# First-group hidden tiles 2 and 3 transposed by DMA, reciprocal deviations by pairs of tiles, last output store on SyncE's queue, and a new instruction order

### Which function is being tuned?

```python
# x: (8, 2048, 1024); attention weights 1024 x 1024; INNER = 4096
xn = layernorm(x)                                # no scale, no bias, eps 1e-5
q, k, v = xn @ Wq.T + bq, xn @ Wk.T + bk, xn @ Wv.T + bv
s = q @ k.T / sqrt(1024)
p = softmax(s with all but the 32 largest of each row set to -inf)
x = x + (p @ v) @ Wo.T + bo

z = layernorm(x)
gate = silu(act_quant(z) @ weight_quant(w_gate).T)
up = act_quant(z) @ weight_quant(w_up).T
x = x + act_quant(gate * up) @ weight_quant(w_down).T
# act_quant(a): round(a * 127 / max|a| of the row), scaled back
# weight_quant(w): clip(round(w / mean|w|), -1, 1), scaled back
```

### What was edited?

1. Tiles 2 and 3 of the first group no longer go through `trans_k` on TensorE and `k_out` on ScalarE. SP issues four DMA transposes for them, between weight pieces 10 and 11 of gate and up.
2. GpSimd's `rstd1` works on two tiles at once: one addition and one power for a pair, where there were two of each; the product for the odd tile stays.
3. The two halves of the last tile's output are stored by SP instead of GpSimd.
4. The lists of all engines are ordered anew in layernorm, attention and the first group: transpositions of P in halves, rounded LN2 tiles, residual sums, weight passes and loads change places.

The core of the diff (of the new order, a part of each engine's list):

```diff
 PST_ORDER = (
     "x0 x1 x2 x3 x4 x5 x6 x7 x8 x9 x10 x11 x12 x13 x14 x15 p0 p1 p2 p3.0 m0 p3.1 p4 p5 p6 p7 r0 r1 p8 r2 "
-    "p9 r3 p10 r4 r5 p11 p12 p13 p14 p15 r6 r7 r8 r9 r10 r11 r12 r13 m1 r14 r15 k0 k1 k2 k3")
+    "p9 r3 r4 p10 p11.0 r5 p11.1 p12 p13 p14 p15 r6 r7 r8 r9 r10 r11 r12 m1 r13 r14 r15 k0 k1")
...
+N_KPE = 2
+
+
+def kt_uses(hh):
+
+    return sum(1 for j in range(2 * N_KPE, hh + 1) if j % 3 == hh % 3)
...
             def rstd1(t):
+
+                n = t // 2 + 1
                 e.wait_ge(v_bn, t + 1)
-                e.tensor_scalar(out=rstd[:, t:t + 1], in0=mv[:, t, 1:2], scalar1=EPS, scalar2=None,
-                                op0=ALU.add).then_inc(g_ve, 1)
-                e.wait_ge(g_ve, t + 1)
-                if t == 0:
+                e.tensor_scalar(out=rstd[:, t - 1:t + 1], in0=mv[:, t - 1:t + 1, 1], scalar1=EPS,
+                                scalar2=None, op0=ALU.add).then_inc(g_ve, 1)
+                e.wait_ge(g_ve, n)
+                if t == 1:
                     e.wait_ge(g_const, 2)
-                e.tensor_tensor(out=rstd[:, t:t + 1], in0=rstd[:, t:t + 1], in1=mhalf[:],
+                e.tensor_tensor(out=rstd[:, t - 1:t + 1], in0=rstd[:, t - 1:t + 1], in1=mhalf[:],
                                 op=ALU.pow).then_inc(g_rstd, 1)
...
+            stage_load(0)
+            stage_load(1)
+            ln1_xn(13)
+            stage_load(2)
             rstd1(15)
...
-            for c in range(NT):
-                for hf in range(2 if c == NT - 1 else 1):
...
+            for c in range(NT - 1):
+                e.wait_ge(v_y, c + 1)
+                e.dma_start(out=y_d[c * 128:(c + 1) * 128, :], in_=x2l[c % 2][:]
+                            ).then_inc(d_y[c % 2], 16)
...
-            def k_trans(g, cc):
-                for hf in range(2):
...
+            def k_trans(g, cc, hf):
+                hh = 2 * (4 * g + cc) + hf
+                e.wait_ge(v_kq, hh + 1)
+                if g:
                     e.wait_ge(p_dn, 4 * (g - 1) + cc + 1)
...
+                else:
+                    e.wait_ge(a_t, PST["r", 15, 0] + 1)
+                e.dma_start_transpose(out=k_fm[cc][:, 16 * hf:16 * hf + 16, :], in_=kq[hh % 3][:]
+                                      ).then_inc(d_kt[hh % 3], 16)
...
-            for i in range(7, 16):
+            for i in range(13, 16):
+                xd_load(i)
+            for i in range(7, 11):
+                gu_load(i)
+            k_trans(0, 2, 0)
+            k_trans(0, 2, 1)
+            k_trans(0, 3, 0)
+            k_trans(0, 3, 1)
+            for i in range(11, 16):
                 gu_load(i)
...
+            for hf in range(2):
+                e.wait_ge(v_y, NT + hf)
+                e.dma_start(out=y_d[S - 128:S, 512 * hf:512 * hf + 512],
+                            in_=x2l[1][:, 512 * hf:512 * hf + 512]).then_inc(d_yl, 16)
+            e.wait_ge(d_yl, 16 * 2)
...
             def down(g):
-                    if g >= 1:
+                    if c >= N_KPE:
                         for hh in (2 * c, 2 * c + 1):
-                            e.wait_ge(d_kt[hh % 3], 16 * ((hh - 8) // 3 + 1))
+                            e.wait_ge(d_kt[hh % 3], 16 * kt_uses(hh))
...
 # TensorE's list, attention
             scores(8)
+            scores(9)
+            trans_xq(0)
             attnv(4)
-            trans_xq(0)
-            scores(9)
             scores(10)
+            trans_xq(1)
             attnv(5)
-            scores(11, 0)
-            trans_xq(1)
-            scores(11, 1)
+            scores(11)
...
 # TensorE's list, first and second group
-            trans_k(0, 0)
-            trans_k(0, 1)
-            gateup(1, 0, 0)
-            gateup(1, 0, 1)
-            gate(1, 0, 2)
+            gateup(0, 7, 3)
+            trans_k(0, 0)
+            gateup(1, 0, 0)
+            trans_k(0, 1)
+            for cc in range(1, 4):
+                gateup(1, 0, cc)
             trans_k(0, 2)
-            up(1, 0, 2)
             trans_k(0, 3)
-            trans_k(1, 0)
-            gateup(1, 0, 3)
             gate(1, 1, 0)
-            for i in range(1, 4):
+            for i in range(4):
                 trans_k(1, i)
             up(1, 1, 0)
-            trans_k(2, 0)
-            trans_k(2, 1)
-            gate(1, 1, 1)
-            trans_k(2, 2)
-            up(1, 1, 1)
-            trans_k(2, 3)
-            trans_k(3, 0)
-            gateup(1, 1, 2)
-            trans_k(3, 1)
-            trans_k(3, 2)
-            gateup(1, 1, 3)
-            trans_k(3, 3)
+            for cc in range(1, 4):
+                gateup(1, 1, cc)
...
 # VectorE's list, layernorm
-            ln1_stats(0)
-            ln1_stats(1)
+            for i in range(4):
+                ln1_stats(i)
             ln1_xn(0)
-            ln1_stats(2)
-            ln1_stats(3)
+            ln1_stats(4)
+            ln1_stats(5)
             ln1_xn(2)
-            for i in range(4, 10):
+            for i in range(6, 9):
                 ln1_stats(i)
             ln1_xn(4)
```

More of the change, by code:

```diff
@@ L351, in dt_load @@
                             ).then_inc(d_dt[i], 16)
-            rstd1(0)
             rstd1(1)
+            rstd1(3)
             ln1_xn(1)
-            rstd1(2)
-            rstd1(3)
+            rstd1(5)
             ln1_xn(3)
-            for i in range(4, 10):
-                rstd1(i)
+            rstd1(7)
             ln1_xn(5)
+            rstd1(9)
             ln1_xn(7)
-            rstd1(10)
             wvo_load(0)
+            wvo_load(1)
             ln1_xn(9)
+            wvo_load(2)
             rstd1(11)
[L367 to L370, removed]
             wvo_load(3)
-            rstd1(14)
             wvo_load(4)
             ln1_xn(11)
+            for i in range(5, 8):
+                wvo_load(i)
+            rstd1(13)
+            stage_load(0)
+            stage_load(1)
+            ln1_xn(13)
+            stage_load(2)
             rstd1(15)
[L376 to L379, removed]
             ln1_xn(15)
-            for i in range(35):
+            for i in range(3, 35):
                 stage_load(i)
@@ L485, in _ @@
             rstd_2(6)
-            stage_load(73)
-            stage_load(74)
+            for i in range(73, 76):
+                stage_load(i)
             rstd_2(7)
             rstd_2(8)
-            stage_load(75)
             stage_load(76)
@@ L1038, in _ @@
             scores(8)
+            scores(9)
+            trans_xq(0)
             attnv(4)
-            trans_xq(0)
-            scores(9)
             scores(10)
+            trans_xq(1)
             attnv(5)
-            scores(11, 0)
-            trans_xq(1)
-            scores(11, 1)
+            scores(11)
             trans_p(8)
             attnv(6)
-            attnv(7)
             trans_xq(2)
             trans_p(9, 0)
-            qprime(3, 0)
+            attnv(7)
             trans_p(9, 1)
-            qprime(3, 1)
-            qprime(3, 2)
-            attnv(8)
+            for i in range(3):
+                qprime(3, i)
             trans_xq(3)
             qprime(3, 3)
-            trans_p(10)
-            for i in range(12, 15):
-                scores(i)
+            attnv(8)
+            scores(12)
+            scores(13)
+            trans_xq(4)
+            trans_p(10, 0)
             attnv(9)
-            trans_xq(4)
+            scores(14)
+            trans_p(10, 1)
+            trans_p(11, 0)
+            attnv(10)
             trans_xq(5)
-            trans_p(11)
-            attnv(10)
+            scores(15)
+            trans_p(11, 1)
             trans_p(12, 0)
-            scores(15)
             attnv(11)
             trans_p(12, 1)
+            trans_p(13)
             attnv(12)
-            trans_p(13)
             attnv(13)
@@ L1084, in _ @@
                 gateup(0, 2, cc)
-            gateup(0, 3, 0)
             trans_xq(6)
-            for cc in range(1, 4):
+            for cc in range(4):
                 gateup(0, 3, cc)
             gateup(0, 4, 0)
+            gateup(0, 4, 1)
             trans_xq(7)
+            gateup(0, 4, 2)
             trans_xq(8)
-            gateup(0, 4, 1)
-            gateup(0, 4, 2)
             trans_xq(9)
             gateup(0, 4, 3)
-            gate(0, 5, 0)
-            trans_xq(10)
-            up(0, 5, 0)
+            gateup(0, 5, 0)
             gateup(0, 5, 1)
             gate(0, 5, 2)
-            trans_xq(11)
+            trans_xq(10)
             up(0, 5, 2)
@@ L1385, in _ @@
             qprime(1, 2)
-            pt_out(1)
+            pt_out(1, 0)
+            abs_pass(9)
             qprime(1, 3)
-            abs_pass(9)
+            pt_out(1, 1)
             wprime(3)
@@ L1500, in _ @@
             qprime(3, 2)
+            xq_out(3)
+            softmax(10)
+            qprime(3, 3)
             ternary_pass(16)
[L1502 removed]
+            ternary_pass(17)
             ln2_center(4)
[L1504 to L1507 removed]
             scores(12, 0)
@@ L1513, in _ @@
```

(147 more changed lines are left out.)

258 lines of the change are left out of this document (102 added, 156 removed).

### Where does the old version spend its time?

The page is one execution under the profiler, slowest core; times in us unless marked ns, Lnnn a source line. Parts: engine busy times, 40 slices in busy tenths (PEclk is TensorE's granted clock), DMA queues, the critical chain, the costliest instruction groups (busy, mean ns, idle before and its releaser), DMA issues.

```text
span 1198.6 us, 16823 instructions; the slowest of 8 cores (1189.9 to 1198.6 us)
## 1 busy us (share of the span) xinstructions
PE 1135.3 (95%) x5832; PEld 526.5 (44%) x5832; DVE 625.7 (52%) x906; ACT 569.9 (48%) x561; POOL 256.3 (21%) x344
## 2 busy tenths in 40 slices
PE   5889999999999986998999899999999999999996
PEld 2544443345444443444445344444444444444442
DVE  3727999411599999458884244323335233443200
ACT  1446897844677866557999442502215012215000
POOL 0650111140555554112242441000000000000000
PEclk9789999999999998999999899999999999999998
DMA  9798667752988688879855876474212762214730
GB/s 279 234 198 258 208 215 245 249 173 105 292 275 303 237 294 287 287 272 313 282 179 151 298 265 218 110 164 113 71 71 57 161 170 71 71 36 94 157 101 35
DMA packets 104066, 227.62 MB, mean 190 GB/s; under 512 B 55856, under 2 KB 55856, under 8 KB 91696
## 3 DMA queue, kind: packets, MB, share of 16 engines
q0 software_dynamic: 25136, 138.47, 36.0%
q1 hardware_dynamic: 70688, 72.36, 21.5%
q10 hardware_dynamic: 8160, 15.73, 4.0%
HBM read 188.83 MB, written 29.36 MB: 182 GB/s over the span
## 4 chain that ended last, share of the span: by engine, by line
PE 73%; DVE 10%; issue 8%; DMA 5%; SPq 1%; POOL 1%; ACT 1%; DVEq 0%; POOLq 0%; ACTq 0%
PE psA L920 17%; PE psA L932 17%; PE psA L961 9%; PE psC L961 9%; PE psA L825 5%; PE psA L862 5%; PE psC L898 4%; DMA xs<-x 3%; PE psA L798 3%; PE psA L836 2%; DMA ut<-scr_tu 2%; DVE fh L1751 1%; DVE qinvx L1802 1%; PE psA L865 1%; PE psT L779 1%
## 5 line engine op out<-in xcount | busy, mean ns | idle before, releaser
L920 PE MATMUL psA<-gt,qx 128*128 128x512 fp8e4 x1024 | 244.9, 382 | 5.7 <-DMA ut<-scr_tu 5.7
L932 PE MATMUL psA<-ut,qx 128*128 128x512 fp8e4 x1024 | 242.6, 380 | 0.5 <-DVE h L1868 0.5
L1324 ACT ACTIVATE sg<-psA,sclg 128x512 f32<-128x512 f32 x128 | 87.7, 685 | 309.5 <-PE psA L920 309.1
L1868 DVE SCALAR_TENSOR_TENSOR h<-psA,sclu,sg 128x512 f32<-128x512 f32 x128 | 95.8, 750 | 224.7 <-PE psA L932 199.5
L920 PEld LDWEIGHTS psA<-gt,qx 128*128 128x128 bf16 x1024 | 100.1, 98 | 126.0 <-issue 10.3
L932 PEld LDWEIGHTS psA<-ut,qx 128*128 128x128 bf16 x1024 | 100.1, 98 | 121.6 <-issue 3.0
L825 PE MATMUL psA<-xn_fm,qx 128*128 128x512 bf16 x512 | 113.0, 379 | 2.8 <-ACT qx L1212 1.7
L961 PE MATMUL psC<-dt,k_fm 128*128 128x512 fp8e4 x512 | 111.2, 379 | 0.0
L961 PE MATMUL psA<-dt,k_fm 128*128 128x512 fp8e4 x512 | 111.2, 379 | 0.0
L333 POOL TENSOR_SCALAR stg<-stg,wm,wnm 128x2048 f32<-128x2048 f32 x48 | 101.2, 2112 | 38.1 <-DMA stg<-wd_r 12.3
L1238 ACT ACTIVATE stg<-stg 128x2048 f32<-128x2048 f32 x48 | 91.4, 1905 | 0.9 <-DMA stg<-wu_r 0.9
(11 more groups left out here) (153 smaller groups left out, 1263.0 us busy)
## 6 DMA issues: line engine op xcount, KB each, us to landing
stg<-wg_r POOLq DMA_DIRECT2D x32, 1024.0 KB, 7.9
stg<-wu_r POOLq DMA_DIRECT2D x32, 1024.0 KB, 7.4
stg<-wd_r POOLq DMA_DIRECT2D x32, 1024.0 KB, 8.8
gt<-scr_tg SPq DMA_DIRECT2D x17, 512.0 KB, 6.0
ut<-scr_tu SPq DMA_DIRECT2D x17, 512.0 KB, 9.7
xs<-x SPq DMA_DIRECT2D x16, 512.0 KB, 7.0
x2r<-x SPq DMA_DIRECT2D x16, 512.0 KB, 6.5
scr_x<-x2r SPq DMA_DIRECT2D x16, 512.0 KB, 5.9
```

Source lines behind the costliest of these rows:

```text
L920: mm = e.matmul(psA[cc % 2][:, 0:512], qx[:, c, ic, :], gt[i][:, ic * 512:(ic + 1) * 512], start=(ic == 0), stop=(ic == NE - 1))
L932: mm = e.matmul(psA[cc % 2][:, 512:1024], qx[:, c, ic, :], ut[i][:, ic * 512:(ic + 1) * 512], start=(ic == 0), stop=(ic == NE - 1))
L1324: e.activation(out=sg[cc % 2][:], in_=psA[cc % 2][:, 0:512], func=AF.Silu, bias=0.0, scale=sclg[:, c:c + 1]).then_inc(a_sg, 1)
L1868: e.scalar_tensor_tensor(out=h[cc][:, oc * 512:(oc + 1) * 512], in0=psA[cc % 2][:, 512:1024], scalar=sclu[:, c:c + 1], in1=sg[cc % 2][:], ...
```

### How long did it take before?

| What | Value |
|---|---|
| Time, three runs | median 1201.33 us (1201.33 to 1205.89) |
| The profiled execution, own time | 1200.2 us |
| Its span, slowest core | 1198.6 us (cores 1189.9 to 1198.6) |
| Granted TensorE clock, mean of the eight cores | 0.977 to 0.983 of full speed |
| Busy share of the span | TensorE 95%, VectorE 52%, ScalarE 48%, GpSimd 21% |
| Stretch 30 to 70 us | TensorE 34.34 of 40.00 us busy, granted clock 0.83, DMA share 0.82 |
| Stretch 450 to 500 us | TensorE 40.67 of 50.00 us busy, granted clock 0.87, DMA share 0.89 |
| Stretch 640 to 680 us | TensorE 35.21 of 40.00 us busy, granted clock 0.91, DMA share 0.85 |
| Last output store | VectorE's sum from 1187.32 for 0.75 us, GpSimd's issue from 1188.63 for 0.55 us |

### What was expected?

TensorE was taken to set the pace at the first group's hand-over, 618 to 673 us; 1201.3 - 3.8 - 2.5 - 0.8 - 0.9 = 1193.3 us, 8 times in 10 between 1184 and 1204.

### Did it help?

Slower: a run takes 1.2% more time than it did.

The changed kernel takes 1217.47 us (median of 6 runs, 1214.89 to 1221.22) against 1202.25 us before: a ratio of 1.0121, 95% interval 1.0101 to 1.0140, so it is 1.2% slower, where 1193.3 us was forecast. In some runs the cores of one die show a lower granted clock and the time is 1 to 14% longer; the medians here are over all runs, the ratios and their intervals over the others alone.

What follows compares the result with a forecast made beforehand.

Steps and rivals of the forecast that it cites:

- The wait that the transposes cause: First group's hand-over to the second: DMA transposes landing in 4.4 to 11.4 us; about 2.5 us return as longer weight wait.
- The relief of TensorE: First group, tiles 2 and 3: 64 transposes at 98 ns each leave TensorE's stream, 6.3 us.
- The net of 3.8 us: First group's hand-over: 6.3 us off TensorE's stream less about 2.5 us of longer weight wait.
- The way to end slower, 1208.1 us: Weight piece 11 comes 11.4 us late behind a transpose, reordered attention adds 5 us; chance of slower 0.11.
- The new order of attention, 0.9 us counted as a gain: Attention: the order shifts TensorE's 14.6 us of waits for VectorE's sums, VectorE's work stays the same; 0.9 us saved.
- Pairs of deviations, 2.5 us at the start: Start: halving GpSimd's small operations returns about a third of TensorE's 8.6 us wait for normalised tiles, 2.5 us.
- The last store by SP, 0.8 us: Kernel's end: SP's queue spares GpSimd's half microsecond of issue and some of its start, 0.8 us.

### Why was the prediction wrong?

**The main cause.** The changed kernel is 1.2% slower (1217.5 us against 1202.3) because a DMA transpose of quantised h meets the restart of the down weights' stream. The fourth of the new transposes is issued 0.3 us after the stream's first store; in the ten microseconds from 655 us on all DMA traffic crawls (74 to 94 GB/s, where the kernel before moves 235 to 333), the loads of gate and up weights land after 27 to 32 us in place of 9 to 13, and TensorE waits 21.7 us for them in one piece, 4.8 before. With each DMA transpose replaced by a plain copy of the same bytes in the same packets, the kernel took 1198.8 us: 18.4 us of the time belong to the transposes as transposes. With one of those copies issued into the stream as late as that transpose, 0.3 to 0.4 us after its first store, it still took 1199.4 us. The second cause is the new order of attention, 11 us; what the other parts gained, some 16 us, covers about half of the two.

**The wait that the transposes cause.** The forecast took 6.3 us off TensorE's stream and let 2.5 of them come back as a longer wait for gate and up weights. This is the step that failed: the wait grew from 4.8 to 21.7 us. The prediction priced the transposes by their landing in the kernel before, 4.4 to 11.4 us, which is measured in a part of the kernel where the weight stream is over, and took that price into a stretch where the DMA engines were already 0.85 busy. The landing of a transfer tells what it costs itself; here the cost fell on the others.

**The relief of TensorE.** The net of 3.8 us came near, since with copies the gain over the transpositions on TensorE is 4.3 us, but by luck: both parts were off and cancelled. Of the 64 transposes each was counted as its weight load of 98 ns. In the trace before, the first of a run of 16 starts 0.89 us ahead of the matmul that follows the run, so each takes 0.056 us; their weight loads, 16 x 98 ns or 1.57 us, must run beside other work. So 64 take 3.6 us and not 6.3 (start and length in us, line, operation, count):

```profile
650.03 1.06 PE L887 MATMUL psT<-eye_sb,kq 128*128 128x128 bf16 x16
650.92 1.89 PE L920 MATMUL psA<-gt,qx 128*128 128x512 fp8e4 x8
```

And with copies nothing came back: the wait for up weights is 4.1 us, with the transpositions on TensorE 4.2 (2.5 to 6.1 and 0.3 to 8.7 on the eight cores).

**Transposes alone and beside the stream.** In a quiet stretch, before the stream resumes, the first three transposes land in 4.3 to 6.6 us on the eight cores, copies of the same tiles in 4.1 to 7.1 us. The Trainium skill ("Advanced Engine Details and Errata", X-Bar Transpose) says that on trn2 a transposing DMA is as fast as a regular one: these numbers agree. Beside the stream its loads of 1 MB land after a median of 33.0 us with the transpose and 10.5 us with a late copy (14.6 to 33.8 and 8.4 to 10.5 on the eight cores). The Trainium skill's "DMA: Bandwidth & Descriptors" (Rules for kernel authors) says, where it tells how to keep transposes from corrupting one another, that a transpose next to ordinary DMAs needs nothing; it speaks of no time there, and in time such transposes cost 18.4 us here.

**The way to end slower, 1208.1 us.** The forecast's strongest way to lose was that SP, issuing in order, brings weight piece 11 late behind one slow transpose, with 5 us more of waits in attention. It named the right load and the wrong mechanism. SP issued that piece at 663.7 us, 3.6 us after its buffer came free at 660.1; it landed 32 us after that. On two other cores SP had finished issuing the transposes over 4 us before it issued the piece, and TensorE still waited 13.8 and 19.5 us in total. The 11.4 us taken as the worst case were a third of what the fourth transpose needed (33.6 us).

**The new order of attention, 0.9 us counted as a gain.** Wrong in sign, and the second cause; the 5 us allowed for it in the way to end slower were under half. With the new order added to a kernel that otherwise has the old one, the time rose by 0.9%, 11 us. It was argued that VectorE's work, being the same, sets the stage's time; but TensorE's waits there come from several engines, and an order that has less waiting for one had more for others: for VectorE's sums 9.7 us in place of 14.1, for softmax 6.5 in place of 2.1, and new waits of 5.6 and 3.0 us for rounded tiles and transposed P, 27.1 us in place of 19.2 together. The same matmuls also ran longer, 282.1 us in place of 276.9, at a granted clock of 0.94 in place of 0.97. Which of the moved items does it wasn't separated. A page of the profile doesn't show this from the old order; without a reason for a gain, the term should have been zero with a wide range.

**Pairs of deviations, 2.5 us at the start.** Right as far as it is shown. With the pairs and the new order of the first layernorm added to the store's edit, the first V' matmul starts 3.2 us earlier (190.2 and 187.0 us, medians of the eight cores; in the changed kernel 2.2 us on the slowest core), and as was argued GpSimd's part of TensorE's waits falls, in the changed kernel from 6.0 to 0.5 us, and VectorE's rises from 2.6 to 6.6. At the end of the kernel only 1.0 us of it shows by the ratios, less than their intervals resolve, and which of the two edits does it wasn't separated.

**The last store by SP, 0.8 us.** Right in sign and ten times too small. With this edit alone the kernel took 1194.1 us in place of 1203.1; from the last sum to the end of the span it is 2.4 us in place of 10.5. The store itself lands in 2.3 us by GpSimd's queue and in 2.1 by SP's, so the saving is not in the transfer. It is in a DRAIN of 7.3 us that closes GpSimd's list, and that could start only when GpSimd's last store had landed; with that store on SP's queue it runs while TensorE still works. The prediction read only the rows of the last store and didn't compare them with the end of the span, 9.4 us after GpSimd's last row ended: a gap in the very table that it had before it.

Summed against the terms of the forecast: the transposes cost 18.4 us and TensorE's relief brings 4.3, where a net gain of 3.8 was counted (17.9 us off); attention's order 11.1 in place of -0.9 (12.0 off), the first group's new order 1.0 that wasn't counted, the start 1.0 by the ratios in place of 2.5 (1.5 off), and the store 10.6 in place of 0.8 (9.8 the other way). That is 17.9 + 12.0 + 1.0 + 1.5 - 9.8 = 22.6 us, and 1193.3 + 22.6 = 1215.9, with 1217.5 measured. The measured steps are differences along one chain of ratios, so they had to add up; single steps are good to a few microseconds (the trace puts the store at 8.1 us, and the steps of 1.0 aren't resolved).

### What carries over to other kernels?

Before work is moved from an engine to the DMA queues, look at what else the DMA engines carry at that moment, and price the move by the loads that would be held up, not by the landing of the same transfer in a quiet stretch; a DMA transpose in particular is better kept out of a large stream, as far as this one case shows. Put a gap between the last visible row and the end of the span on the list of things to remove, and look in it for instructions that aren't counted as busy. A change that bundles a reordering with other edits should be taken apart first: here 12 us of gain and 4 us of relief were buried under 11 us from a new order and 18 us from the transposes.

### What did the runs show of the hardware that had not been expected?

- A DMA transpose of 512 KB lands in 4.3 to 6.6 us in a quiet stretch; issued into a running stream of 1 MB loads and 256 KB stores, it takes 20.6 to 34.6 us on the eight cores, and on the slowest core the DMA engines move 74 to 94 GB/s for ten microseconds while they count as fully busy. A plain copy in the same 256-byte runs, issued into the same stream, takes 20.7 to 24.0 us but leaves the stream's loads at 8.4 to 10.5 us.
- A last output store from GpSimd's queue is followed by a DRAIN of GpSimd's of 7.3 us before the span ends, although the transfer has landed: issued at 1188.6, landed 2.3 us later, DRAIN from 1191.0, end at 1198.6 us. With the store on SP's queue the DRAIN (7.2 us) is over before VectorE's last sum, and the span ends 2.4 to 2.9 us after that sum.
- A DMA transpose takes SP 1.3 to 4.4 us to issue in the quiet part of the first group, a copy of the same tile 0.6 to 0.7 us; the one that met the stream took 3.9 to 15.0 us on the eight cores, 11.3 on the slowest.
- A 128 x 128 transposition on TensorE costs 0.056 us in a run of 16, though its weight load of 98 ns is longer than that.
